# Head factors by logarithm and exponential, weight halves one batch later

## What was changed

The mean squares stay without EPS in all batches but the first. ScalarE forms a seed for each factor: the logarithm of the mean square plus EPS, and the exponential of minus half of it. VectorE makes one Newton step of three operations on the seed; EPS is added within its second operation. The eleven operations `factors(i + 1, 0)` to `factors(i + 1, 10)` and the separate addition of EPS are left for batch 0 alone. A table set with both functions is loaded on ScalarE ahead of the loop.

`weight_low` in the body of batch i now works on piece i - 1; body 0 does none, and the last piece is done after the router's choice of the experts. The store of the 2 MB of token rows on SyncE's queue is issued after the first two groups of weight pieces in place of ahead of them.

```diff
@@ sync: the order of stores and loads
-            sp.dma_start(tok_r[0:TOK, 0:T].rearrange("(b p) t -> p b t", p=P), rows[:, :, T:2 * T]).then_inc(S["keep"], 16)
...
             weight_pieces(0, 0)
             weight_pieces(1, 1)
+            sp.dma_start(tok_r[0:TOK, 0:T].rearrange("(b p) t -> p b t", p=P), rows[:, :, T:2 * T]).then_inc(S["keep"], 16)
             weight_pieces(2, 0)
             weight_pieces(3, 1)
@@ scalar
             act.wait_ge(S["gb"], 1)
+            act.wait_ge(S["eps"], 1)
+            nc.scalar.preload_act_table_set("natural_log_exp_and_others")
+
+            def seeds(b):
+
+                act.wait_ge(S["mean"], b + 1)
+                unless_first(act, S["qkn"], 2 * b)
+                nc.scalar.activation(rs[:], ms[:], ACT.Ln, bias=weps[:]).then_inc(S["ln"], 1)
+                act.wait_ge(S["ln"], b)
+                nc.scalar.activation(rs[:], rs[:], ACT.Exp, scale=-0.5).then_inc(S["seed"], 1)
...
                 qT_out(i)
+                if after:
+                    seeds(i + 1)
                 if after >= 2:
                     scaled(i + 2)
@@ vector
             def mean_squares(b):
                 dve.wait_ge(S["sq"], b + 1)
                 v.tensor_reduce(ms[:], sq.rearrange("p (h d) -> p h d", d=DK1), AX.X, ALU.add).then_inc(S["mean"], 1)
+
+            def plus_eps(b):
                 dve.wait_ge(S["mean"], b + 1)
                 v.tensor_scalar(ms[:], ms[:], EPS, None, ALU.add).then_inc(S["ms"], 1)
+
+            def refined(b, k):
+
+                if k == 0:
+                    dve.wait_ge(S["seed"], b)
+                    step = square(newt[:], rs[:])
+                else:
+                    dve.wait_ge(S["nw"], STEPS + 3 * (b - 1) + k)
+                    if k == 1:
+                        step = v.scalar_tensor_tensor(out=newt[:], in0=ms[:], scalar=EPS, in1=newt[:], op0=ALU.add, op1=ALU.mult)
+                    else:
+                        step = better(rs[:], newt[:])
+                step.then_inc(S["nw"], 1)
...
                 kT_out(i)
-                weight_low(i, 0, par, half)
-                if after:
-                    factors(i + 1, 0)
+                if weights:
+                    weight_low(i - 1, 0, 1 - par, half)
                 if results:
                     logits(i - 2)
-                if after:
-                    factors(i + 1, 1)
                 if before:
                     contexts_by_token(i - 1)
-                if after:
-                    factors(i + 1, 2)
-                if before:
                     denominators(i - 1)
                 if after:
-                    factors(i + 1, 3)
-                if after:
-                    factors(i + 1, 4)
+                    refined(i + 1, 0)
                 if before:
                     quotients(i - 1)
                 if after:
-                    factors(i + 1, 5)
-                    factors(i + 1, 6)
+                    refined(i + 1, 1)
                 if before:
                     quotients_by_column(i - 1)
                 if after:
-                    factors(i + 1, 7)
-                    factors(i + 1, 8)
-                    factors(i + 1, 9)
-                    factors(i + 1, 10)
+                    refined(i + 1, 2)
                     scaled_qk(i + 1)
-                weight_low(i, 1, par, half)
+                if weights:
+                    weight_low(i - 1, 1, 1 - par, half)
                 if after:
                     low_parts(i + 1)
-                weight_low(i, 2, par, half)
+                if weights:
+                    weight_low(i - 1, 2, 1 - par, half)
...
-            body1(0, 0, 0, results=False, before=False)
+            body1(0, 0, 0, results=False, before=False, weights=False)
...
             last.then_inc(S["r"], 1)
 
+            for n in range(3):
+                weight_low(LAST, n, 1, U - 1)
             dve.wait_ge(S["rx"], 2)
```

More of the change, by code:

```diff
@@ L238, in program @@
         wz = sb("wz", [P, 1])
+        weps = sb("weps", [P, 1])
         lmx = sb("lmx", [P, B])
@@ L284, in program @@
             "w2a", "w2r", "w2", "emb", "gcol", "gg", "gb", "gmx",
[1 row of a table removed]
+            "ssq", "rstd", "nwx", "xr", "xt3", "xnT", "qkv", "sq", "raw", "mean", "ms", "nw", "ln", "seed", "eps", "qkn", "qg", "h4", "l4",
             "qT", "qTe", "kTe", "s3", "e3", "v1", "c3", "cq1", "rd3", "on", "oT", "t3", "te3", "lg",
@@ L406, in _ @@
             nc.gpsimd.memset(vu[:], 1.0).then_inc(S["ones"], 1)
+            nc.gpsimd.memset(weps[:], EPS).then_inc(S["eps"], 1)
             pool.wait_ge(S["idx"], 16)
@@ L1464, in scaled_qk @@
                 dve.wait_ge(S["raw"], b + 1)
-                dve.wait_ge(S["nw"], STEPS * b + STEPS)
+                dve.wait_ge(S["nw"], STEPS + 3 * b)
                 unless_first(dve, S["h4"], 2 * b)
@@ L1516, in weight_low, with body1 @@
                                 ).then_inc(S[f"wsl{n}"], 1)
-            def body1(i, par, half, results=True, before=True, after=True):
+            def body1(i, par, half, results=True, before=True, after=True, weights=True):
                 if after:
@@ L1566, in meanwhile3 @@
                     mean_squares(0)
+                    plus_eps(0)
                     for k in range(4):
@@ L1582, in _ @@
             with dve.Fori(1, U - 1) as u:
-                body1(2 * u, 0, u)
+                body1(2 * u, 0, u - 1)
                 body1(2 * u + 1, 1, u)
-            body1(LAST - 1, 0, U - 1)
+            body1(LAST - 1, 0, U - 2)
             body1(LAST, 1, U - 1, after=False)
```

## What the kernel has to compute

```python
def _rms_norm(x, g):
    y = x * jax.lax.rsqrt(jnp.mean(x * x, axis=-1, keepdims=True) + EPS)   # EPS = 1e-06
    return y * g

xn = _rms_norm(x, g_norm) * (1.0 + scale) + shift
qkv = xn @ W_qkv
q, k, v = ...                               # 16 heads of 16
q = _rms_norm(q, g_q)                       # the head factors: rsqrt(mean square + EPS)
k = _rms_norm(k, g_k)
logits = jnp.einsum('bhqd,bhkd->bhqk', q, k) * d ** (-0.5)
attn = jax.nn.softmax(logits, axis=-1)
o = jnp.einsum('bhqk,bhkd->bhqd', attn, v)
x1 = o + o @ W_out
probs = jax.nn.softmax(x1 @ Wr + br, axis=-1)     # the router
top_w, top_idx = jax.lax.top_k(probs, 1)
# each token: x + top_w * (silu(x1 @ Wg[e]) * (x1 @ Wu[e])) @ Wd[e], with e = top_idx
```

## Baseline

| what | us |
|---|---|
| median of three runs | 701.62 |
| the profiled execution | 697.13 |
| its span in the trace | 695.5 |
| TensorE matmul busy | 576.1 (83%) |
| VectorE busy | 414.1 (60%) |
| ScalarE busy | 325.3 (47%) |
| GpSimd busy | 119.0 (17%) |

### Its profile

How to read it: one execution, slowest core, us unless ns; L and a number is a source line. 1 busy time by engine, 2 the same in 40 slices (tenths; PEclk the granted TensorE clock), 3 DMA queues, 4 the chain that set the end, 5 groups by cost and what they waited for, 6 DMA issues and landing times. The chain is left out here.

```text
span 695.5 us, 15435 instructions
## 1 busy us (share of the span) xinstructions
PE 576.1 (83%) x5113; PEld 346.3 (50%) x5147; DVE 414.1 (60%) x947; ACT 325.3 (47%) x592; POOL 119.0 (17%) x161
## 2 busy tenths in 40 slices
PE   3799999999879999796487877875299999999992
PEld 1344555555546655353354444543156666666661
DVE  1676898899853434342789999996423333333331
ACT  2455777777743234244467777763022222222220
POOL 4211212214311000000000000000203333322221
PEclk9987999999999999998589999997599999999997
DMA  8854555545820000007545565660101111111110
GB/s 293 208 120 121 133 118 123 131 118 127 162 62 2 1 1 0 1 1 179 162 105 143 139 148 139 151 145 23 39 9 46 45 45 41 31 38 38 46 31 3
DMA packets 29415, 60.30 MB, mean 87 GB/s; under 512 B 5989, under 2 KB 16647, under 8 KB 26952
## 3 DMA queue, kind: packets, MB, share of 16 engines
q1 hardware_dynamic: 20624, 25.68, 12.5%
q0 software_dynamic: 6432, 18.46, 12.5%
q10 hardware_dynamic: 2328, 15.75, 9.4%
HBM read 58.75 MB, written 7.81 MB: 96 GB/s over the span
## 5 line engine op out<-in xcount | busy, mean ns | idle before, releaser
L1266 DVE TENSOR_REDUCE nmax<-PB 128x2 f32<-128x512 f32 x128 | 85.7, 682 | 22.9 <-PE PB L822 21.1
L532 ACT ACTIVATE probs<-PC 128x512 f32<-128x512 f32 x128 | 74.1, 609 | 22.3 <-PE PC L834 21.3
L751 ACT CAST probs<-PC 128x1024 bf16<-128x1024 f32 x19 | 19.2, 1012 | 113.7 <-PE PC L1177 95.3
L1678 DVE TENSOR_TENSOR probs<-PC,probs 128x1024 bf16<-128x1024 f32 x19 | 23.3, 1225 | 80.8 <-ACT probs L751 71.4
L1169 PE MATMUL PA<-arena,probs 128*128 x227 | 54.2, 390 | 7.5 <-issue 3.7
L822 PE MATMUL PB<-small 64*128 64x256 bf16 x256 | 52.1, 294 | 6.3 <-DVE nmax L1266 6.0
L1188 PE MATMUL PD<-arena,probs 128*128 x456 | 53.1, 273 | 2.5 <-issue 2.5
L1169 PE MATMUL PB<-arena,probs 128*128 x210 | 48.6, 379 | 0.9
L447 POOL DMA_DIRECT2D arena<-in_w_all x16 | 8.5, 532 | 234.6 <-DVE arena L1515 138.3
L1188 PEld LDWEIGHTS PD<-arena,probs 128*128 128x128 bf16 x456 | 44.4, 98 | 8.3 <-issue 3.4
L834 PE MATMUL PC<-small 64*128 64x256 bf16 x256 | 46.7, 284 | 0.7 <-DVE small L1282 0.5
(11 more groups left out here) (208 smaller groups left out, 1130.4 us busy)
## 6 DMA issues: line engine op xcount, KB each, us to landing
arena<-idx_low ACTq DMA_DIRECT2D x15, 1024.0 KB
wst<-in_w_all SPq DMA_DIRECT2D x48, 256.0 KB, 2.7
arena<-in_w_all POOLq DMA_DIRECT2D x16, 384.0 KB, 5.5
arena<-in_idx_all SPq DMA_DIRECT2D x1, 2176.0 KB, 9.8
arena<-in_cond SPq DMA_DIRECT2D x16, 128.0 KB, 7.4
small<-in_x SPq DMA_DIRECT2D x16, 128.0 KB, 10.2
arena<-idx_low POOLq DMA_DIRECT2D x2, 1024.0 KB, 14.5
tok_r<-rows SPq DMA_DIRECT2D x1, 2048.0 KB, 14.3
```

Of the source, the lines that this page charges most:

```text
L532: nc.scalar.activation(probs[:, c, o], PC[:, o], ACT.Exp, scale=SCALE0).then_inc(S["ex"], 1)
L1266: v.tensor_reduce(nmax[:, c, s, :], PB[:, s * 512:(s + 1) * 512].rearrange("p (a k) -> p a k", k=T), AX.X, ALU.max, negate=True).then_inc( ...
```

## Measured

Faster: a run takes 3.6% less time than it did.

The changed kernel took 678.16 us (median of 4 runs, 672.29 to 679.81) against 702.15 us (4 runs, 699.9 to 705.38) on the same chip: a ratio of 0.964 with a 95% interval of 0.957 to 0.971, 24 us faster.

What follows compares the result with a forecast made beforehand. VectorE was taken to set the pace in the second attention, with ScalarE idle 0.56 to 0.62 us a batch until the queries are scaled. Terms 9 + 8 - 1 = 16 us took 701.6 to about 685 us, range 674 to 696.

Steps and rivals of the forecast that it cites:

- the steady batches: Second attention, VectorE: nine fewer small operations on a batch's head factors save 0.65 us in each of 14 batches, about 9 us.
- the first wait: First batches: weight halves wait 9.3 us for the weight DMA; one batch of delay and earlier-issued pieces remove 8 us.
- given back in the router: Last batch's three weight halves move into the router's chain: 2.0 us back at most, counted as 1 us.
- the end of ScalarE's second exponential caps the gain at 0.65 us a batch: Steady batches: high parts start only 0.62 us sooner before ScalarE's own order holds them; counted as 0.65 us a batch.
- The two activations on ScalarE: ScalarE, each batch: the factors' logarithm and exponential should fit into the 0.90 us in which it waits for scores.
- The strongest way to end slower: ScalarE: logarithm shares no function table; two 1.3 us loads in each of 15 batches, 38 us, giving 724 us.

## Review

### Why the prediction was right in direction and short in one term

The forecast was 685 us (674 to 696) from three terms: 9 us in the steady batches, 8 us from the first wait, 1 us given back in the router, 16 us in all. The time was 678.16 us, 24 us less than before by the medians; in the traces the stretches that hold these terms changed by 13.3, 9.25 and 1.3 us, 21.2 us net.

**The main cause is the shorter batch.** A batch is counted from one copy of the keys on VectorE to the next. With the new factors alone, weight halves and store as before, the kernel took 685.5 us against 701.4 us, and ten steady batches took 8.222 us each against 9.184 us. The weight halves a batch later, without the new factors, left the period at 9.184 us. The second cause is the wait of 9.26 us for the weight pieces in batch 0, the first, which came back (9.51 us) with the new factors alone. The two gains do not simply add: 15.9 us with the factors alone and 11.4 us with the store's order alone make 27.3 us, where the whole change gave 24 us.

**The step that missed: that the end of ScalarE's second exponential caps the gain at 0.65 us a batch.** The gain was 0.96 us. The kind of limit was right: after the change ScalarE goes from the second exponential to the high parts without idle time, and leaving out the three remaining Newton operations as well changed nothing (8.223 us). Its size was wrong, since I looked at one side of the round trip only. Between the second exponential's start and that of the high parts 0.73 us went, the idle 0.62 us and 0.11 us because the next operation starts 1.00 us behind the exponential's start and not 1.11 us, its whole duration. The rest was on the other side: the addition of EPS, one of the nine removed operations, stood between the mean squares and the copy of the keys, ahead of the scores, so its 0.21 us came off every batch. Put back alone, it lengthened the period from 8.223 to 8.484 us. I had counted it among the operations whose gain the cap cuts off. From the high parts to the copy of the keys the path runs through VectorE's own order, two low parts, a weight half and the mean squares without idle time, and not through TensorE's transposes, which are over before.

**The two activations on ScalarE: free, as said.** The prediction placed them in the 0.90 us in which ScalarE waited for scores. Without them the period stayed at 8.222 us, and a wait of 0.59 us stood in their place. But the two use up that time: in the changed kernel ScalarE goes from the high parts (424.52) to the next batch's first exponential (428.81) without idle time, while the scores for it (started at 428.36, 0.41 us) are done only just before. More work on ScalarE there would probably no longer be free; no run tried it.

**The first wait: 8 us forecast, all 9.26 us gone.** I left 1 us of it in place; nothing stayed, in batch 0 or behind it. But the wait is not the gain: with the store behind the pieces and the old factors, batch 0 became 8.26 us shorter (20.68 to 12.42 us, with TensorE's granted clock at 0.86 of full speed there) and batch 1 1.89 us (11.00 to 9.11 us, clock 0.69 to 1.00). The 9.25 us of the changed kernel's batch 0 hold the new factors as well. I also credited the delay and the order of the store together, and the runs show that each alone does all of it: the store behind the pieces gave 690.1 us, the delay alone 690.7 us, both with no wait in batch 0. So one of them should be spare in the changed kernel, though neither was tried alone with the new factors.

**The router: 1 us forecast.** With the delay alone the way from the last key copy to the token list took 23.88 us, with the order alone 22.95 us: 0.93 us for the three halves, as they run while TensorE counts the tokens. In the changed kernel this stretch was 1.27 us longer than before, at 24.21 us, but with the new factors alone it was 21.48 us. Of those 2.73 us the three halves explain 0.86: from the last choice of an expert to the running sums VectorE took 2.41 us with them and 1.55 us without. The other 1.87 us lie ahead of them, where TensorE's matmuls were busy 6.98 us against 5.11 us for the same work, at a granted clock of 0.66 of full speed against 0.88; what lowered the clock is open. That the order alone would therefore serve the new factors better than both is argued from these runs, not run.

**The strongest way to end slower, two table loads a batch, did not come.** Of the trace's four table loads, as many as before, one lies right ahead of the loop and none in it. ScalarE's timeline of the changed kernel:

```profile
314.67 1.28 ACT L706 ACT_TABLE_LOAD   x1
```

The Trainium skill, in "ScalarE: Activation LUTs" (Table sets: the hidden batching unit), has a set that holds both the logarithm and the exponential, so that one load serves both; this trace agrees, with one load of 1.28 us. The kernel before had its load in batch 0, 1.28 us at 322.94, right ahead of the first exponential, so the new one adds none. Nor is it what delays the first copy of the keys by 1.10 us: the last part of the feed-forward, ahead of the load, already started 1.14 us later on VectorE (313.33 against 312.19).

**The rest of the difference.** The three terms leave 1.45 us that the changed kernel's trace lost ahead of key copy 0 and behind the token list, and the profiled pair lies 19.8 us apart where the medians lie 24.0 us apart. The runs of each kernel scatter over 5 to 8 us, so I read nothing from that.

### What to carry to other kernels

In a software pipeline over several engines, ask of each small operation whether it stands on the round trip from batch to batch: here one of 0.18 us on it cost 0.26 us a batch, and three beside it cost nothing. Work out the new period by adding up the whole round trip, with both sides of the engine that will wait next, rather than from the one wait that ends last now. Here that trip still holds a weight half of some 0.6 us, between the low parts and the mean squares. Taking it out alone would by these traces not shorten the batch by as much, as ScalarE has no idle time left ahead of the first exponential; that is argued, not run. And where a load is waited for only in the first turn, try first to issue it ahead of a large store: that alone removed a wait of 9.3 us here, and it cost no work elsewhere, where a delay by one batch cost 0.93 us at the end.

### What the runs showed of the hardware beyond what I expected

The clock takes back part of the gain in the first batches, and in which batch differs from kernel to kernel. The windows from key copy 1 to 2 (us, busy time and count of each engine, granted clock of TensorE, DMA share, GB/s), first of the changed kernel:

```profile
334.50:345.04 10.54, 9.21 (x62) 5.70 (x66) 7.37 (x19) 6.78 (x14) 0.53 (x1) 0.68 0.42 104
```

and of the kernel before with only the store's order changed:

```profile
335.54:344.65 9.11, 7.03 (x76) 4.52 (x78) 8.70 (x28) 6.59 (x12) 0.11 (x1) 1.00 0.86 213
```

The changed kernel needs 1.4 us more for this batch, though its later batches are shorter. Its granted clock was 0.68 of full speed there, a mix of the two levels of 1.2 and 2.4 GHz, against 1.00; its values' matmuls took 1.89 us against 1.13 us, and the next projection 2.67 us against 1.88 us. This is no loss against the kernel before, which took 11.00 us there at 0.69. And the kernel with only the store's order changed had its fall one batch earlier: from key copy 0 to 1 its clock was 0.86 and it took 12.42 us, the changed kernel 1.00 and 11.43 us. Over both batches together the kernel with the store's order alone takes 21.53 us, the changed kernel 21.97 us and the kernel before 31.68 us.

What makes the clock fall in one batch or the other stays open. TensorE had idled 3.40 us just before batch 1's first matmuls in the changed kernel (at 335.28, behind the row scales of the second half of the batches), 2.54 us in the kernel with the store's order alone, and 2.12 us in the kernel before (at 343.43), whose clock fell there too. So the length of this one idle stretch does not sort the three kernels.
